# Releasing a shared PSUM bank when its hash has been copied instead of when the experts are chosen

### Which function is being tuned?

```python
x = x + _L1_xattn_ref(_layernorm(x), ctx_768, ...)   # query, key, value; softmax over 120 keys
x = x + _L1_ffn_ref(_layernorm(x), expert_weights, hyperplanes)

def _L1_xattn_ref(image_features, text_features, Wq, bq, Wk, bk, Wv, bv):
    query = jnp.einsum('bqi,ih->bqh', image_features, Wq) + bq
    key = jnp.einsum('bkt,th->bkh', text_features, Wk) + bk
    value = jnp.einsum('bkt,th->bkh', text_features, Wv) + bv
    weights = jax.nn.softmax(jnp.einsum('bqh,bkh->bqk', query, key) * scale, axis=-1)
    return jnp.einsum('bqk,bkh->bqh', weights, value)

def _L1_ffn_ref(x, expert_weights, hyperplanes):
    chunk_emb = xr.mean(axis=2)                     # one embedding per chunk of 128 tokens
    proj = chunk_emb @ hyperplanes                  # the hash: 6 numbers per chunk
    bits = (proj > 0).astype(jnp.int32)
    e1 = jnp.sum(bits * powers, axis=-1)
    weakest = jnp.argmin(jnp.abs(proj), axis=-1)
    e2 = jnp.bitwise_xor(e1, (2 ** weakest).astype(jnp.int32))
    for idx in (e1, e2):
        out = out + jnp.einsum('bcld,bcde->bcle', xr, expert_weights[idx])
    return out * 0.5
```

### Which lines change?

The copy of the hash out of the bank counts up a semaphore of its own, `hash_out`. TensorE waits for that one, and no longer for `picked_ok`, before it writes the next values or hashes into the bank. VectorE waits for `hash_out` where it waited for its own counter before it reads the copy; the number of its operations and waits is the same.

```diff
@@ tail_programs
-    stats_ok, factors_ok, emb_ok, picked_ok, both_ok, y_ps, y_ok = map(sem, (
-        "stats_ok", "factors_ok", "emb_ok", "picked_ok", "both_ok", "y_ps", "y_ok"))
+    stats_ok, factors_ok, emb_ok, hash_out, picked_ok, both_ok, y_ps, y_ok = map(sem, (
+        "stats_ok", "factors_ok", "emb_ok", "hash_out", "picked_ok", "both_ok", "y_ps", "y_ok"))
@@ tail_vector, choose(g)
             dve.wait_ge(v_ps, v_no("hash", g) + 1)
-            link(dve.tensor_copy(proj, v_bank[0:PER, 0:NB]))
+            dve.tensor_copy(proj, v_bank[0:PER, 0:NB]).then_inc(hash_out, 1)
+            dve.wait_ge(hash_out, g + 1)
             dve.scalar_tensor_tensor(weights, proj, 0.0, powers, ALU.is_gt, ALU.mult)
@@ tail_tensor, values(b)
             if last[0] == "hash":
-                pe.wait_ge(picked_ok, last[1] + 1)
+                pe.wait_ge(hash_out, last[1] + 1)
@@ tail_tensor, hashes(g)
             if before[-1][0] == "hash":
-                pe.wait_ge(picked_ok, g)
+                pe.wait_ge(hash_out, g)
```

### What did one profiled run look like?

The page is one execution under the profiler, slowest core; times in us unless marked ns, Lnnn a source line. Parts: engine busy times, 40 slices in busy tenths (PEclk is TensorE's granted clock), DMA queues, the critical chain, the costliest instruction groups (busy, mean ns, idle before and its releaser), DMA issues.

```text
span 1114.8 us, 24383 instructions
## 1 busy us (share of the span) xinstructions
PE 1038.1 (93%) x8490; PEld 800.2 (72%) x8490; DVE 780.9 (70%) x1748; ACT 636.5 (57%) x1160; POOL 590.0 (53%) x924
## 2 busy tenths in 40 slices
PE   5689999999989999999999999999999999988976
PEld 4456777777767777777777777777777767877864
DVE  4577788788777556666677878878788744568772
ACT  2335666666656666666664556666666676654430
POOL 3343444555545545555666988778787711134340
PEclk9889999999999999999999999999999999999989
DMA  6986676565656346754451756556566680045446
GB/s 194 120 100 95 99 104 92 95 88 73 93 75 81 61 79 93 121 93 93 93 69 21 101 71 86 86 70 85 77 83 88 85 94 8 15 126 159 140 151 207
DMA packets 123626, 104.94 MB, mean 94 GB/s; under 512 B 26841, under 2 KB 123241, under 8 KB 123497
## 3 DMA queue, kind: packets, MB, share of 16 engines
q1 hardware_dynamic: 117794, 99.71, 55.3%
q10 hardware_dynamic: 5712, 3.68, 1.5%
HBM read 29.47 MB, written 4.19 MB: 30 GB/s over the span
## 4 chain that ended last, share of the span: by engine, by line
PE 80%; DVE 9%; DMA 4%; issue 3%; SPq 2%; ACT 2%; POOL 1%; ACTq 0%; DVEq 0%; POOLq 0%
PE l_o L1077 13%; PE l_ring L1142 11%; PE l_sT L1061 11%; PE l_copy L1123 8%; PE l_ring L1092 7%; PE l_ring L1179 7%; PE l_copy L1100 4%; PE l_ring L1162 3%; DVE l_nmax L915 3%; PE l_ring L1190 2%; PE l_sT L1720 2%; DMA qstack<-l_qpart 2%; PE l_copy L1170 1%; PE l_sT L1744 1%; DVE l_tokk L936 1%
## 5 line engine op out<-in xcount | busy, mean ns | idle before, releaser
L714 ACT ACTIVATE l_probs<-l_sT 128x1024 f32<-128x1024 f32 (+1 forms) x320 | 322.7, 1024 | 119.4 <-PE l_sT L1061 74.0
L915 DVE TENSOR_REDUCE l_nmax<-l_ring 128x2 f32<-128x512 f32 (+1 forms) x384 | 249.9, 675 | 106.6 <-PE l_ring L1092 101.2
L1061 PE MATMUL l_sT<-qstack,kstack 99*128 99x256 bf16 (+2 forms) x1280 | 184.4, 272 | 1.1 <-ACT l_probs L714 1.1
L1077 PE MATMUL l_o<-l_probs,v_heads 128*32 128x256 f32 (+1 forms) x2560 | 158.5, 383 | 0.0
L1092 PE MATMUL l_ring<-kstack,qstack 96*128 96x256 bf16 (+1 forms) x1024 | 140.0, 249 | 19.8 <-DMA qstack<-l_qpart 6.3
L1061 PEld LDWEIGHTS l_sT<-qstack,kstack 99*128 99x128 bf16 (+2 forms) x1280 | 126.6, 104 | 24.7 <-ACT l_probs L714 2.0
L1092 PEld LDWEIGHTS l_ring<-kstack,qstack 96*128 96x128 bf16 x1024 | 75.5, 98 | 76.4 <-DVE l_nmax L915 23.2
L1142 PE MATMUL l_ring<-wT,l_zT 128*128 128x256 f32 x512 | 126.4, 385 | 3.5 <-DVE l_tokk L936 2.6
L1077 PEld LDWEIGHTS l_o<-l_probs,v_heads 128*32 128x32 f32 (+1 forms) x2560 | 72.8, 109 | 57.2 <-issue 17.0
L573 POOL TENSOR_SCALAR factors<-mv 128x2 f32<-128x2 f32 (+1 forms) x77 | 17.5, 227 | 177.5 <-DVE mv L972 151.4
L1142 PEld LDWEIGHTS l_ring<-wT,l_zT 128*128 128x128 f32 x512 | 90.9, 190 | 23.4 <-issue 13.6
(11 more groups left out here) (200 smaller groups left out, 1875.2 us busy)
## 6 DMA issues: line engine op xcount, KB each, us to landing
qstack<-l_qpart SPq DMA_DIRECT2D x288, 128.0 KB, 4.2
kstack<-l_kpart SPq DMA_DIRECT2D x192, 128.0 KB, 5.1
kstack<-in_experts SPq DMA_DIRECT2D x36, 256.0 KB, 3.1
kstack<-l_kpart SPq DMA_DIRECT2D x96, 60.0 KB, 3.3
qstack<-in_experts SPq DMA_DIRECT2D x20, 256.0 KB, 3.1
out_y<-x_res SPq DMA_DIRECT2D x16, 256.0 KB, 3.8
l_cx<-in_ctx SPq DMA_DIRECT2D x32, 90.0 KB, 3.1
x_res<-in_x SPq DMA_DIRECT2D x1, 2048.0 KB, 15.7
```

Source lines behind the costliest of these rows:

```text
L714: act.activation(probs[g % 4][0:kp, :], sT[g % 2][0:kp, :], ACT.Sigmoid if sig(u) else ACT.Exp, scale=HD ** -0.5).then_inc(p_ok, 1)
L915: dve.tensor_reduce(nmax[u % 2][:, tt, h0:h0 + hb], bank("s", u, i)[:, 0:hb * sk].rearrange("p (h k) -> p h k", h=hb), AX_X, ALU.max, nega ...
L1061: i = pe.matmul(sT[g % 2][0:kp, j * S:(j + 1) * S], kstack[u % SLOTS][0:rows_used, col * width(u) + kt * kp:col * width(u) + (kt + 1) * kp ...
L1077: i = pe.matmul(o_bank[32 * j:32 * (j + 1), group % 2, :], v[u % 2][0:kp, kt, 4 * group + j, :], probs[g % 4][0:kp, j * S:(j + 1) * S], st ...
```

### How long did it take before?

| | before |
|---|---|
| time, median of 3 | 1116.27 us (1112.7 to 1116.56) |
| profiled execution: its time, its span | 1116.71 us, 1114.8 us |
| TensorE (PE) busy | 1038.1 us, 93% |
| VectorE (DVE) busy | 780.9 us, 70% |
| ScalarE busy | 636.5 us, 57% |
| GpSimd (POOL) busy | 590.0 us, 53% |
| chain that ended last | PE 80%, DVE 9%, DMA 4% |
| granted TensorE clock, mean | 0.989 |

### What happened to the run time?

Faster: a run takes 0.8% less time than it did.

| | before | after |
|---|---|---|
| time, median (6 runs each) | 1116.41 us | 1107.24 us |
| ratio of the times, 95% interval | | 0.992 (0.9898 to 0.9942) |
| profiled execution: its time, its span | 1116.71, 1114.8 us | 1106.0, 1104.2 us |
| chain that ended last: PE / DVE / DMA | 80 / 9 / 4% | 81 / 8 / 3% |

The kernel is 0.8% faster, 9.2 us by the medians; the interval of the ratio allows 6.5 to 11.4 us. The forecast was 1113.4 us with a range down to 1110, so it missed on the side of the gain.

What follows compares the result with a forecast made beforehand. The prediction took TensorE to set the pace, then to wait at `out` for VectorE's bias addition. Five groups at 0.4 us plus 0.9 us for the first gave 2.9 us: 1116.3 - 2.9 = 1113.4 us, range 1110 to 1116.8.

Steps and rivals of the forecast that it cites:

- TensorE is the limit in this stretch: From 973 to 1071 us TensorE sets the pace, waiting only at its values matmuls (L1744): 9.5 us in six groups.
- The step that failed: At `out` (L1763): with values early, TensorE waits for VectorE's bias addition (L1583), starting 0.4 us earlier, not 1.55.
- The terms of the sum: Earlier starts of `out` (L1763): 0.4 us for each of five groups, 0.9 us for the first; 2.9 us.
- The upper bound of the gain: All six waits at the values matmuls returned, 9.5 us, or 1106.8, if VectorE's chain were shorter than read.
- the VectorE chain: Choice, expert residual (L1606), normalisation (L1555), bias addition (L1583) ahead of `out`; without a gap from 1012.56 to 1014.23.
- The fear: Choice operations lengthen beside GpSimd's additions, 0.8 us in each of six groups, ending about 1118; slower by over 0.5%: 0.03.

### Why was the prediction wrong?

The main cause of the result: in six groups TensorE stood, 9.5 us in all, ahead of its values matmuls, for a PSUM bank that VectorE had emptied with the first operation of its choice of experts. This wait was pure loss, because nothing later in the same period of the tail needed those values. Released right after the copy, the wait vanished. Five of its six parts, 8.0 us, lie between TensorE's first and sixth set of hash matmuls; that stretch fell from 90.1 to 82.5 us, so 7.6 us came back there, most of the 9.2 us between the medians (in 19 later runs the kernel before had a median of 1114.76 us, which leaves 7.5 us). The prediction gave 2.9 us in all.

Point by point:

- That TensorE is the limit in this stretch and waits there for one thing only, was right. Afterwards only 0.8 us of waits is left in the six groups.
- The step that failed: the prediction let `out` (probabilities times values) wait for the bias addition that VectorE does in the same period, so that `out` would start only some 0.4 us earlier than before. It took the values made just ahead of `out` in the list for its input. The table of leads in the kernel has `v` at 1 and `out` at 0: in period p the values of batch p + 1 are made, and `out` of batch p uses those of the period before. The trace after shows it directly: `out` began at 1006.92 us, the bias addition of that period at 1007.74 us. With this dependency added to the changed kernel the time was 1113.46 us, and TensorE waited 5.6 us in six groups at `out`. The gain over the kernel before was then 1.8 us by the ratio (0.2 to 3.3), where 2.9 had been forecast, so this one step is enough to explain the miss. That the time itself falls on the forecast 1113.4 us is partly luck: the kernel before had a median of 1114.76 us in those runs, not 1116.3. The terms of the sum were of the right size or too small: counted from the hash, `out` began 1.0 us sooner than before in the first group (0.9 forecast) and 0.4 to 0.9 us sooner in the others (0.4 forecast).
- The same stood in the trace of before. In the group that the prediction read, `out` began at 1014.71 us, 0.5 us after the end of the bias addition, but TensorE had been busy with the keys (L1729) until then; a start that follows the engine's own previous work does not show a dependency. And in the period ahead of that group, which has no choice, `out` began 0.4 us before the bias addition did, which rules the dependency out. Timeline before:

```profile
1004.32 1.04 PE L1763 MATMUL l_o<-l_qpart 120*128 120x256 f32 x4
...
1004.73 0.41 DVE L1583 TENSOR_TENSOR l_qpart<-l_sT,bc_in_v 120x256 f32<-120x256 f32 x1
...
1013.82 1.05 PE L1729 MATMUL l_sT<-l_cxT,wT 128*128 128x120 f32 x8
```

- The upper bound of the gain was given as 9.5 us, or 1106.8 us, if the VectorE chain were no limit. The chain was none, and 1107.24 us was measured; a gain of over 0.5% had been given a chance of 0.12.
- The fear that VectorE's small operations would last still longer beside GpSimd's additions of expert pairs, and eat the gain, did not come true. They do last longer beside them in both kernels, but from the copy to the last operation the choice took 3.7 us before and 3.5 us after in the third group, and TensorE no longer waits for its end.
- The gain of the last of the six waits, 1.5 us, is not seen: from the sixth hash to the end it is 50.0 us before and 50.3 us after. In this part TensorE also waits for VectorE and for the loads of experts. But over the six kernels profiled this part took 48.6 to 51.1 us, a spread that is wider than the wait in question, so whether that wait was given back or hidden by this scatter stays open.

Three more runs carry the cause. With the old release kept and only the values moved behind `out` in the order of jobs, the kernel took 1108.87 us (ratio to before 0.9938, interval 0.9915 to 0.9961), and the wait was gone as well. With the release moved from the first to the sixth operation of the choice it took 1107.67 us, with 1.4 us of waits in two groups; so a release that comes still earlier than TensorE's own next work is worth nothing that can be measured here. With only the second wait of the change, that of the hashes, moved to the new semaphore, it took 1116.03 us (1.001, 0.9993 to 1.0027): the gain is that of the wait of the values, and the other wait brings 0.8 us at most.

The change agrees with what the Trainium skill, page "PSUM — Partial Sum Buffer", section "PSUM bank collisions raise a hardware error", asks for: guard PSUM by bank and quadrant, not by address. The values are written over the hash here, so a wait between the two is needed in any case, and by this rule it would be needed in other columns of the bank as well; the change keeps the wait and binds it to the last operation that reads the bank. No run here left the guard out.

### What carries over to other kernels?

A shared buffer should be released by its last reader, not by the end of the job that the reader belongs to; here it brought nearly all of the waiting engine's idle time (7.6 of 8.0 us in the stretch measured), and releasing earlier than that engine comes to the buffer brought no more (the release in the middle of the choice was as good as the one at its start). Before deciding how much of a removed wait comes back, look up which iteration's data the next job takes. In a software pipeline the job behind the wait in the list may not depend on it at all. The lead of each job (how many batches it runs ahead) decides it, and so does a single place in the trace where the supposed consumer starts before the producer has ended. Where a wait can't be released earlier, moving the waiting job behind work that doesn't need it gave nearly the same (1108.87 against 1107.24 us).

### What did the runs show of the hardware?

Some VectorE operations on 4 x 6 elements that take 0.15 to 0.21 us alone took 0.7 to 1.3 us beside GpSimd additions. Timeline after, GpSimd and VectorE:

```profile
1003.29 2.49 POOL L1435 TENSOR_TENSOR qstack<-kstack 128x512 f32<-128x512 f32 x2
...
1003.61 0.97 DVE L1626 SCALAR_TENSOR_TENSOR l_tok_sin<-l_tok_sin 4x6 f32<-4x6 f32 x1
1004.61 0.15 DVE L1627 TENSOR_REDUCE l_tok_sin<-l_tok_sin 4x1 f32<-4x6 f32 x1
1004.79 1.01 DVE L1628 SCALAR_TENSOR_TENSOR l_tok_sin<-l_tok_sin 4x6 f32<-4x6 f32 x1
```

The two GpSimd additions, about 1.25 us each, end at about 1004.5 and 1005.8 us, and the two long VectorE operations end at 1004.58 and 1005.80 us. Both of these read two tensors from SBUF; the reduction between them reads one and took its usual 0.15 us although the second addition was running. In the first group, without GpSimd additions beside it, the same operation L1626 took 0.21 us.

The Trainium skill, page "SBUF — State Buffer", section "SBUF: two separate sides", describes this: a VectorE operation with two SBUF inputs and a GpSimd operation that reads SBUF take a shared pair of ports as an exclusive lock, and the later one is blocked until the other has ended. The trace agrees: each of the two VectorE operations ended with the addition beside it, and took about 0.8 us more than its 0.2 us alone.

In the kernel before, this lengthening probably made most of the wait at the bank. The choice, from the copy to its last operation, took 2.0 us in the first group, which has no additions beside it, and 3.7 us in the third. Timeline before, the two groups:

```profile
974.91 0.15 DVE L1620 COPY l_tok_sin<-l_sT 4x6 f32<-4x6 f32 x1 [0.63 <-PE l_sT L1773]
...
976.71 0.19 DVE L1633 TENSOR_SCALAR l_tok_sin<-l_tok_sin 4x1 int32<-4x1 f32 x1
...
1008.85 0.15 DVE L1620 COPY l_tok_sin<-l_sT 4x6 f32<-4x6 f32 x1 [0.21 <-PE l_sT L1773]
...
1012.34 0.19 DVE L1633 TENSOR_SCALAR l_tok_sin<-l_tok_sin 4x1 int32<-4x1 f32 x1
```

With 2.0 us the choice of the third group would have ended at about 1010.9 us, when TensorE was still at its expert matmuls (until about 1011.1 us). By this estimate, which no run tested, the wait would have been gone in that group even with the old release; in the first group, where TensorE has no expert matmuls, it would not.
